# Layer 1's attention in a two-layer gated cross-attention and expert network: the place of a batch's residual and LN statistics on VectorE, and the form of the expert one-hot

## The chip, the core and the metric

The kernel runs on one core of a Trainium2 chip. The core has a matrix engine (TensorE, PE), a vector engine (VectorE, DVE), a scalar engine (ScalarE, ACT), a general engine (GpSimd, POOL) and a queue for transfers (SyncE, SP). Each works through its own list of instructions in order; they wait for each other by semaphores. The metric is the time of one execution on the device in microseconds (us); lower is better.

## The reference

Eight batches of 128 tokens with 512 features pass through two layers, each of a cross-attention to a context and a feed-forward part with experts. The change touches layer 1's attention and the choice of an expert behind it. Cut to that:

```python
# x: (8, 128, 512), after layer 0
q = layernorm(x) @ w_q.T;  k = ctx @ w_k.T;  v = ctx @ w_v.T      # 32 heads of 16, 8 key groups
s = einsum('bghnd,bgsd->bghns', q, k) / 4
s = where(mask, s, finfo.min)
a = softmax(s)
o = einsum('bghns,bgsd->bghnd', a, v) -> (8, 128, 512)
x = x + tanh(g_xattn[1]) * (o @ w_out.T)                          # the residual
# experts: each token takes one of 8
xf = layernorm(x).reshape(-1, 512)
selected = argmax(softmax(xf @ gate_w.T + gate_b))
out = sum_j where(selected == j, xf @ expert_w[j].T + expert_b[j], 0)
x = x + tanh(g_ffn[1]) * out
```

## The kernel before

Layer 0's attention fills the span up to about 735 us and its feed-forward part that up to about 865. Then comes layer 1's attention, up to about 1000. Its heads go through in 16 steps, `k` = 0 to 15, of 16 heads each (`QUADS1`), two steps to a batch. A step's scores are four banks of PSUM wide and are worked on in two halves of 1024 columns.

For one step, each engine does this. **PE**: `scores(k)` (L1856), the transposes of the context rows of step k-2 (`rows_back`, L1892), of the probabilities of step k-1 in two halves (`probs_T`, L1871), and its values (L1884, two halves). **DVE**: for each half, `mask_add` (L1455) adds the mask while it takes the scores from PSUM to SBUF (the score eviction), and `maxima1` (L1462) takes the row maxima; between them `rows` (L1469, L1472) normalises the context rows of step k-2. **POOL**: `shift1` (L810) takes off the maximum of each half. **ACT**: `exp1` (L1092) of each half, the copies of the transposed probabilities (`probs_copy`, L1088), the copy of the context (L1129) and a rounding of a piece of the expert weights (L1068), whose remainder POOL makes (L785).

Beside the steps run the tasks of a finished batch, dealt out by `tasks1(k)`:

- `first` (even k, 4 to 16; batch (k-4)/2): PE turns the context rows (`rows_T`, L1905), ACT and DVE split them into a high and a low part (L1096 and `rowsT_low`, L1479), PE multiplies them with w_out (`rows_out`, L443 to L445), and DVE does `residual1` (L1484): x plus gate times the product, and then by `ln_stats` BN_STATS (L1182), BN_AGGR (L1183) and the variance plus epsilon (L1184). POOL makes the reciprocal root by a power (`ln_power`, L706) and the bias (`norm_bias`, L796), in order ahead of its expert piece and of the shifts of the next step. SP stores x for the expert part.
- `second` (odd k, 5 to 17; batch (k-5)/2): ACT normalises the rows (`norm_rows`, L1101), in order between the two halves of its probability copies. PE transposes them (`norm_T`, L1592), in order behind `probs_T` and ahead of the values; ACT copies them (L1106); PE multiplies with the gate weights (`gate1`, L1922), in order ahead of the next step's scores.
- `third` (even k, 6 to 18; batch (k-6)/2): DVE chooses the expert in six small parts strewn between its other work (`choose`): logits (L1419), top (L1421), its index (L1423), the index as a float (L1425), the one-hot row (L1427), and the running counts (L1429).

The order on every engine is that in which the program is written; no planner moves anything. DVE's order of a step is written out in the loop over `k` near L1490; `residual1(first)` stands there as the last entry, behind `part(5)`. Behind the loop follow batch 7's tasks, the expert tables, the scatter and gather of token rows, and 15 tiles of expert products up to the end of the span.

Of the kernel before, what the change touches and what calls it, by code (L numbers as in the profile page):

```python
# [13 lines left out]
ALU = mybir.AluOpType  # L14
# [9 lines left out]
P = 128  # L24
# [23 lines left out]
NE = 8  # L48
# [18 lines left out]
def program(nc, x, ctxT, mask, g_xattn, g_ffn, Wq, Wk, Wv, Wo, gate0, up_w, down_w, fc1_w, fc2_w,  # L67
            latent_w, ln_gamma, ln_beta, wqT, wkT, wvT, woutT, gate1T, gate1_b, expertT, expert_b, out):
    ctx = ExitStack()
    with ctx:  # L70
        def sb(name, shape, dt=F32):
            return ctx.enter_context(nc.sbuf_tensor(name, shape, dt))
# [21 lines left out]
        iota8 = sb("iota8", [P, NE])  # L94
# [24 lines left out]
        idxf = sb("idxf", [P, 1])  # L119
        oneh = sb("oneh", [P, B, NE])  # L120
# [317 lines left out]
        def f32(ap):  # L438
            return ap.bitcast(F32)
# [33 lines left out]
        def task_bank(b):  # L473
            return bank[7] if b < B - 1 else bank[3]
# [4 lines left out]
        def scores1(k, half):  # L479
            return work[:, k % 2 * 4 + 2 * half:k % 2 * 4 + 2 * half + 2, :]  # L480

        def heads1(ap):
            return ap.rearrange("p a (h t) -> p (a h) t", h=4)
# [7 lines left out]
        def tasks1(k):  # L491
            first = (k - 4) // 2 if k % 2 == 0 and 4 <= k <= QUADS1 else None
            second = (k - 5) // 2 if k % 2 == 1 and 5 <= k <= QUADS1 + 1 else None
            third = (k - 6) // 2 if k % 2 == 0 and 6 <= k <= QUADS1 + 2 else None
            return first, second, third
# [34 lines left out]
        def _(sp):  # L530
# [10 lines left out]
            def load_late(c):  # L541
                src, _, _, dst = mlp_chunk(c)
                load_raw(c, src, dst)
# [620 lines left out]
        def _(dve):  # L1164
# [13 lines left out]
            def ln_stats(t):  # L1178
                b = t % B
                if t < B:  # L1180
                    dve.wait_ge(x_loaded[b], 16)
                link(dve.bn_stats(stats[:, t % 2, :], X[:, b, :]))  # L1182
                link(dve.bn_aggr(meanvar[:, b, :], stats[:, t % 2, :]))  # L1183
                dve.tensor_scalar(vareps[:, b:b + 1], meanvar[:, b, 1:2], LN_EPS, None, ALU.add).then_inc(ln_stat, 1)  # L1184
# [226 lines left out]
            def choose(b, part):  # L1411


                if part == 0:
                    dve.wait_ge(g1_mm, b + 1)
                else:
                    dve.wait_ge(g1_part, CHOICE * b + part)
                if part == 0:
                    done = dve.tensor_tensor(logit1[:, :], task_bank(b)[:, 0:NE], gb1[:, :], ALU.add)  # L1419
                elif part == 1:  # L1420
                    done = dve.max(top1[:, :], logit1[:, :])  # L1421
                elif part == 2:
                    done = dve.max_index(idx1[:, :], top1[:, :], logit1[:, :])  # L1423
                elif part == 3:
                    done = dve.tensor_copy(idxf[:, :], idx1[:, 0:1])  # L1425
                elif part == 4:
                    done = dve.tensor_scalar(oneh[:, b, :], iota8[:, :], idxf[:, :], None, ALU.is_equal)  # L1427
                else:
                    done = dve.tensor_tensor(chosen[:, b + 1, :], chosen[:, b, :], oneh[:, b, :], ALU.add)  # L1429
                done.then_inc(g1_part, 1)  # L1430

            def slots(first, last, rank):
                n = last - first
                sq = scratch[:, 0:n * NE].rearrange("p (b e) -> p b e", b=n)
                link(dve.tensor_tensor(sq, rank.rearrange("p (b e) -> p b e", b=n), oneh[:, first:last, :], ALU.mult))
                link(dve.tensor_reduce(slotf[:, 0:n], sq, AX_X, ALU.add))
                dve.tensor_copy(slot[:, first:last], slotf[:, 0:n]).then_inc(slots_made, 1)

            def expert_low(n):
                c = chunk_of(n)  # L1440
                _, hi, lo = expert_chunk(c)
                dve.wait_ge(ex_hi, n + 1)
                dve.tensor_tensor(lo, raw[:, c % 4, :], f32(hi), ALU.subtract).then_inc(ex_lo, 1)
# [5 lines left out]
            def mask_add(k, half):  # L1449
                dve.wait_ge(s1_mm, k + 1)  # L1450
                if k >= 2:
                    dve.wait_ge(p1_T, 4 * (k - 2) + 2 * half + 2)
                    if half:
                        dve.wait_ge(o1_back, k - 1)
                dve.tensor_tensor(heads1(scores1(k, half)), heads1(PS[:, 2 * half:2 * half + 2, :]),  # L1455
                                  f32(maskr).unsqueeze(1).broadcast_to([P, 8, P]), ALU.add).then_inc(s1_add, 1)

            def maxima1(k, half):
                dve.wait_ge(s1_add, 2 * k + half + 1)
                if k >= 2:  # L1460
                    dve.wait_ge(s1_sub, 2 * (k - 2) + half + 1)
                dve.tensor_reduce(max1[:, k % 2, 8 * half:8 * half + 8], heads1(scores1(k, half)), AX_X, ALU.max).then_inc(s1_max, 1)  # L1462

            def rows(k):
                b, pair = k // 2, k % 2
                dve.wait_ge(o1_back, k + 1)
                if k >= 1:
                    dve.wait_ge(o1_row, k)
                link(dve.reciprocal(rsum1[:, :].unsqueeze(2), out1()[:, :, D1:D1 + 1]))  # L1469
                if pair == 0 and b >= 2:  # L1470
                    dve.wait_ge(g1_mm, b - 1)
                dve.tensor_tensor(hrow[:, b % 2, :].rearrange("p (g h d) -> p h g d", g=G1, h=SLOTS1)[:, 2 * pair:2 * pair + 2],  # L1472
                                  out1()[:, :, 0:D1].rearrange("p (h g) d -> p h g d", h=2),
                                  rsum1[:, :].rearrange("p (h g) -> p h g", h=2).unsqueeze(3).broadcast_to([P, 2, G1, D1]), ALU.mult
                                  ).then_inc(o1_row, 1)

            def rowsT_low(b):
                dve.wait_ge(o1_hi, b + 1)
                dve.tensor_tensor(OT1[:, b % 2, 1], task_bank(b).rearrange("p (k t) -> p k t", k=KT), f32(OT1[:, b % 2, 0]),  # L1479
                                  ALU.subtract).then_inc(o1_lo, 1)  # L1480

            def residual1(b):
                dve.wait_ge(y1_mm, b + 1)
                dve.scalar_tensor_tensor(out=X[:, b, :], in0=task_bank(b), scalar=gate[:, 1:2], in1=X[:, b, :],  # L1484
                                         op0=ALU.mult, op1=ALU.add).then_inc(y1_acc, 1)
                dve.wait_ge(y1_acc, b + 1)
                ln_stats(3 * B + b)

            for k in range(QUADS1 + 3):
                first, second, third = tasks1(k)  # L1490

                def part(n):
                    if third is not None and third < B - 2:
                        choose(third, n)

                if k < QUADS1:
                    mask_add(k, 0)
                part(0)
                if 2 <= k < QUADS1 + 2:
                    rows(k - 2)  # L1500
                part(1)
                if k < QUADS1:
                    maxima1(k, 0)
                part(2)
                if k < QUADS1:
                    mask_add(k, 1)
                part(3)
                if first is not None:
                    rowsT_low(first)
                if k == QUADS1 + 1:  # L1510
                    rowsT_low(B - 1)
                    dve.wait_ge(g1_rank, 1)
                    slots(0, B - 2, bank[2][:, 0:(B - 2) * NE])
                    expert_low(24)
                    expert_low(25)
                part(4)
                if k < QUADS1:
                    maxima1(k, 1)
                part(5)
                if first is not None:  # L1520
                    residual1(first)
                if k == QUADS1 + 1:
                    residual1(B - 1)
            for part in range(CHOICE):
                choose(B - 2, part)
# [6 lines left out]
            for part in range(CHOICE):  # L1532
                choose(B - 1, part)
# [515 lines left out]
```

## Time and profile before

| | us |
|---|---|
| median of 3 runs | 1109.42 (1108.28 to 1112.38) |
| the profiled execution, its own time | 1111.0 |
| its span in the trace | 1109.2 |
| PE busy | 1032.1 (93%) |
| DVE busy | 606.1 (55%) |
| ACT busy | 515.7 (46%) |
| POOL busy | 424.6 (38%) |

The busy shares are means over stages that differ. A window of the trace gives the same for a stretch; a timeline gives an engine's instructions in order, with the idle time ahead of one and what ended it; the chain of waits follows the work that ended last back through the engines, so that time on it is time of the kernel. Times of day in the text are microseconds from the span's start.

### The profile page before, as it was taken

The page shows a single profiled execution, that of the slowest core. Times are in us where ns is not written, and L with a number is a line of the kernel's source. Part 1 is how long each engine was busy: PE and PEld are TensorE (multiplying, and loading weights), DVE is VectorE, ACT ScalarE, POOL GpSimd, SP SyncE. Part 2 cuts the span into 40 slices and gives each one's busy share as a digit, 9 for nine tenths or more (in the row PEclk, how much of TensorE's full clock was granted, in tenths as well). Part 3 has the DMA queues.
Part 4 walks back from the last instruction along what each step waited for, and adds up shares of the span by engine and source line. Part 5 has one row for each costly group of instructions (what it writes and reads, how often), then busy time and mean ns, then how long its engine had stood idle before and what let it go on. Part 6 is the DMA issues. An engine that isn't in the chain of part 4 may idle for free.

```text
span 1109.2 us, 15793 instructions
## 1 busy us (share of the span) xinstructions
PE 1032.1 (93%) x5819; PEld 853.2 (77%) x5819; DVE 606.1 (55%) x1057; ACT 515.7 (46%) x1187; POOL 424.6 (38%) x340
## 2 busy tenths in 40 slices
PE   7999899999999999999999999999999788885397
PEld 5788788888888888888888888777788556663275
DVE  6612345555555555555555557646656688865232
ACT  4322355555555555555555546431243577763231
POOL 2400433333333333333333325526025566655253
PEclk9999999999999999999999999999999899987599
DMA  9736522222222222222222222310012111116220
GB/s 303 237 108 202 169 86 86 86 86 87 86 86 86 86 86 86 88 87 89 90 90 88 82 95 93 95 58 30 1 38 77 39 33 55 49 51 81 43 95 20
DMA packets 84411, 97.93 MB, mean 88 GB/s; under 512 B 12382, under 2 KB 46942, under 8 KB 84336
## 3 DMA queue, kind: packets, MB, share of 16 engines
q1 hardware_dynamic: 81680, 92.70, 27.5%
q0 software_dynamic: 2656, 4.22, 1.2%
q8 instruction: 48, 0.79, 0.3%
q14 instruction: 27, 0.22, 0.1%
HBM read 77.71 MB, written 22.86 MB: 91 GB/s over the span
## 4 chain that ended last, share of the span: by engine, by line
PE 81%; DVE 7%; issue 3%; DMA 3%; ACT 3%; POOL 2%; SPq 0%; POOLq 0%; DVEq 0%; ACTq 0%
PE PS L443 23%; PE PS L444 22%; PE PS L445 22%; PE PS L1697 5%; PE PS L2006 4%; DMA IDT<-tokid,slot 1%; DVE work L1455 1%; PE PS L1871 1%; PE PS L1592 1%; PE PS L1884 1%; DVE max L1462 1%; ACT work L1092 1%; PE PS L1983 1%; POOL work L810 1%; POOL IDT L851 1%
## 5 line engine op out<-in xcount | busy, mean ns | idle before, releaser
L443 PE MATMUL PS<-arena 128*128 128x512 f32 (+1 forms) x1016 | 375.3, 369 | 14.8 <-DVE arena L1176 6.9
L445 PE MATMUL PS<-arena 128*128 128x512 f32 (+1 forms) x1016 | 370.4, 365 | 0.0
L444 PE MATMUL PS<-arena 128*128 128x512 f32 (+1 forms) x1000 | 364.7, 365 | 0.0
L748 POOL TENSOR_TENSOR work<-work,rinv 128x1024 f32<-128x1024 f32 x64 | 121.2, 1894 | 335.9 <-DVE rinv L1278 335.9
L443 PEld LDWEIGHTS PS<-arena 128*128 128x128 f32 x1016 | 193.0, 190 | 53.3 <-issue 10.8
L445 PEld LDWEIGHTS PS<-arena 128*128 128x128 f32 x1016 | 193.0, 190 | 31.1
L444 PEld LDWEIGHTS PS<-arena 128*128 128x128 f32 x1000 | 190.5, 190 | 28.1
L966 ACT ACTIVATE work<-PS,nmax 128x256 f32<-128x256 f32 x256 | 118.9, 470 | 68.4 <-DVE nmax L1262 68.4
L1262 DVE TENSOR_REDUCE nmax<-PS 128x2 f32<-128x512 f32 x128 | 87.7, 686 | 77.3 <-PE PS L445 77.3
L959 ACT CAST arena_end<-PS 128x512 fp32r<-128x512 f32 x64 | 37.5, 586 | 175.9 <-PE PS L445 175.9
L443 PE MATMUL PS<-arena,arena_end 128*128 128x512 f32 x264 | 108.6, 411 | 2.2 <-DVE arena_end L1271 1.5
L444 PE MATMUL PS<-arena,arena_end 128*128 128x512 f32 x264 | 103.3, 391 | 0.0
L445 PE MATMUL PS<-arena,arena_end 128*128 128x512 f32 x264 | 103.2, 391 | 0.0
L753 POOL TENSOR_TENSOR arena<-raw,arena 128x512 fp32r<-128x512 f32 x56 | 72.5, 1295 | 31.5 <-ACT arena L992 31.5
L1293 DVE SCALAR_TENSOR_TENSOR X<-PS,gate,X 128x512 f32<-128x512 f32 x64 | 48.1, 751 | 66.3 <-PE PS L445 66.3
L1287 DVE TENSOR_TENSOR arena<-PS,arena 128x512 fp32r<-128x512 f32 x128 | 81.9, 681 | 1.2 <-ACT arena L981 1.2
L1282 DVE SCALAR_TENSOR_TENSOR arena<-PS,arena 128x512 fp32r<-128x512 f32 x60 | 41.5, 692 | 56.5 <-ACT arena L973 56.5
L810 POOL TENSOR_TENSOR work<-work,max 128x1024 f32<-128x1024 f32 x32 | 60.6, 1897 | 29.8 <-DVE max L1462 29.8
L981 ACT CAST arena<-PS 128x512 fp32r<-128x512 f32 x128 | 68.7, 595 | 0.3 <-PE PS L1697 0.3
L1697 PE MATMUL PS<-ident,work 128*128 128x128 f32 x512 | 66.2, 272 | 0.0
L1697 PEld LDWEIGHTS PS<-ident,work 128*128 128x128 f32 x512 | 59.5, 140 | 7.7
L443 PEld LDWEIGHTS PS<-arena,arena_end 128*128 128x128 f32 x264 | 49.7, 188 | 11.3 <-DVE arena_end L1271 2.0
(164 smaller groups left out, 1339.2 us busy)
## 6 DMA issues: line engine op xcount, KB each, us to landing
arena<-Kscr SPq DMA_DIRECT2D x64, 256.0 KB, 3.0
arena<-Vscr SPq DMA_DIRECT2D x64, 256.0 KB, 2.6
raw<-in_Wq SPq DMA_DIRECT2D x32, 256.0 KB, 3.5
Kscr<-arena SPq DMA_DIRECT2D x32, 256.0 KB, 2.5
Vscr<-arena SPq DMA_DIRECT2D x32, 256.0 KB, 2.8
raw<-in_Wo SPq DMA_DIRECT2D x32, 256.0 KB, 3.5
raw<-in_expertT SPq DMA_DIRECT2D x32, 256.0 KB, 2.7
work<-in_ctxT SPq DMA_DIRECT2D x8, 256.0 KB, 5.6
```

Source lines behind the costliest of these rows:

```text
L443: pe.matmul(acc, w[0], m[0], start=first, stop=False)
L444: pe.matmul(acc, w[0], m[1], start=False, stop=False)
L445: return pe.matmul(acc, w[1], m[0], start=False, stop=last)
L748: pool.tensor_tensor(pr, pr, rinv[:, c % 2, :].unsqueeze(2).broadcast_to([P, QUAD, KEYS]), ALU.mult).then_inc(p_norm, 1)
L753: pool.tensor_tensor(lo, raw[:, (C_STEP + c) % 4, :], f32(hi), ALU.subtract).then_inc(chunk_split, 1)
L810: pool.tensor_tensor(sc, sc, max1[:, k % 2, 8 * half:8 * half + 8].unsqueeze(2).broadcast_to([P, 8, P]), ALU.subtract).then_inc(s1_sub, 1)
L966: e = act.activation(prob[:, c % 2, h * KEYS:(h + 1) * KEYS], bank[h // 2][:, (h % 2) * KEYS:(h % 2 + 1) * KEYS], ACT.Exp, bias=nmax[:, c ...
L981: act.copy(PT[:, 0, k, :], bank[2 + k]).then_inc(pt_hi, 1)
L1262: dve.tensor_reduce(nmax[:, c % 2, 2 * k:2 * k + 2], bank[k].rearrange("p (h t) -> p h t", h=2), AX_X, ALU.max, negate=True).then_inc(s_ma ...
L1287: dve.tensor_tensor(PT[:, 1, k, :], bank[2 + k], f32(PT[:, 0, k, :]), ALU.subtract).then_inc(pt_lo, 1)
L1293: dve.scalar_tensor_tensor(out=X[:, b, :], in0=bank[5], scalar=gate[:, 0:1], in1=X[:, b, :], op0=ALU.mult, op1=ALU.add).then_inc(y_acc, 1)
L1697: mm = pe.transpose(bank[2 + k][:, h * P:(h + 1) * P], prob[:, (c - 1) % 2, h * KEYS + k * P:h * KEYS + (k + 1) * P], ident[:, :])
```

## The change

Two edits, both in DVE's list. `residual1` of a batch goes from the end of an even step to the next step's start, behind the eviction of its first half and ahead of the rest. The one-hot row is made by a TENSOR_TENSOR with the index broadcast over eight elements, where it was a TENSOR_SCALAR with the index as its scalar.

```diff
-                    done = dve.tensor_scalar(oneh[:, b, :], iota8[:, :], idxf[:, :], None, ALU.is_equal)
+                    done = dve.tensor_tensor(oneh[:, b, :], iota8[:, :], idxf[:, :].broadcast_to([P, NE]), ALU.is_equal)
...
                 if k < QUADS1:
                     mask_add(k, 0)
+                if second is not None:
+                    residual1(second)
                 part(0)
                 if 2 <= k < QUADS1 + 2:
                     rows(k - 2)
...
                 part(5)
-                if first is not None:
-                    residual1(first)
                 if k == QUADS1 + 1:
                     residual1(B - 1)
```

The order of DVE's instructions, at the seam between an even step (k = 6, 8, 10, 12 or 14) and the odd one behind it. L1479 to L1429 are the even step's last entries, L1455 the odd step's first eviction, L1469 and L1472 its context rows:

```order
 L1479 TENSOR_TENSOR arena<-PS,arena 128x512
-L1427 TENSOR_SCALAR oneh<-iota,idxf 128x8
+L1427 TENSOR_TENSOR oneh<-iota,idxf 128x8
 L1462 TENSOR_REDUCE max<-work 128x8
 L1429 TENSOR_TENSOR chosen<-chosen,oneh 128x8
+L1455 TENSOR_TENSOR work<-PS,arena 128x1024
 L1484 SCALAR_TENSOR_TENSOR X<-PS,gate,X 128x512
 L1182 BN_STATS stats<-X 128x6
 L1183 BN_AGGR meanvar<-stats 128x2
 L1184 TENSOR_SCALAR vareps<-meanvar 128x1
-L1455 TENSOR_TENSOR work<-PS,arena 128x1024
 L1469 RECIPROCAL rsum<-PS 128x16
```

The eviction has passed the residual and its three statistics. It waits for the odd step's scores; PE makes these behind `rows_out`, for which the residual waits. This is so for batches 0 to 5 (batch 0 at k = 4, where there is no `choose` yet).

The same list at the seam behind step 16, batch 6:

```order
 L1425 CAST idxf<-idx 128x1
 L1479 TENSOR_TENSOR arena<-PS,arena 128x512
-L1427 TENSOR_SCALAR oneh<-iota,idxf 128x8
+L1427 TENSOR_TENSOR oneh<-iota,idxf 128x8
 L1429 TENSOR_TENSOR chosen<-chosen,oneh 128x8
 L1484 SCALAR_TENSOR_TENSOR X<-PS,gate,X 128x512
```

Here nothing moves, since steps 16 and 17 have no scores of their own. The lists of PE, ACT, POOL and SP are the same in both kernels.

## Rows read from the trace of the kernel before

**Rows 1.** The page, part 1: busy us, share of the span, x instructions.
```profile
PE 1032.1 (93%) x5819; PEld 853.2 (77%) x5819; DVE 606.1 (55%) x1057; ACT 515.7 (46%) x1187; POOL 424.6 (38%) x340
```

**Rows 2.** Windows, one pair: us; busy us (x) by engine; granted clock; DMA.
```profile
917.31:933.53 16.22, 14.15 (x152) 10.57 (x155) 14.08 (x25) 11.77 (x19) 10.88 (x9) 1.00 0.16 50
```

**Rows 3.** Chain of waits, one pair of steps: start us, us, what.
```profile
920.59 1.06 PE PS L1871 x8
...
921.79 0.63 PE PS L1592 x4
...
924.41 0.94 PE PS L1856 x20
```

**Rows 4.** DVE timeline: start us, us, line, operation, shapes [idle before <-releaser].
```profile
917.31 0.75 DVE L1484 SCALAR_TENSOR_TENSOR X<-PS,gate,X 128x512 f32<-128x512 f32 x1 [1.03 <-PE PS L445]
...
919.04 0.15 DVE L1184 TENSOR_SCALAR vareps<-meanvar 128x1 f32<-128x1 f32 x1
919.12 1.23 DVE L1455 TENSOR_TENSOR work<-PS,arena 128x1024 f32<-128x1024 f32 x1
920.26 0.25 DVE L1469 RECIPROCAL rsum<-PS 128x16 f32<-128x16 f32 x1
...
923.26 1.22 DVE L1462 TENSOR_REDUCE max<-work 128x8 f32<-128x1024 f32 x1
925.38 1.22 DVE L1455 TENSOR_TENSOR work<-PS,arena 128x1024 f32<-128x1024 f32 x1 [0.89 <-PE PS L1856]
```

**Rows 5.** POOL timeline, same stretch.
```profile
919.27 0.55 POOL L706 TENSOR_TENSOR rb<-vareps,mhalf 128x1 f32<-128x1 f32 x1 [1.08 <-DVE vareps L1184]
919.92 0.27 POOL L796 TENSOR_SCALAR rb<-meanvar,rb 128x1 f32<-128x1 f32 x1
```

**Rows 6.** ACT timeline, same stretch.
```profile
920.82 0.83 ACT L1101 ACTIVATE hrow<-X,rb 128x512 f32<-128x512 f32 x1
```

**Rows 7.** Chain of waits, end of the loop.
```profile
985.77 1.21 DVE max L1462
...
989.44 1.91 POOL work L810
...
991.37 0.02 ACT work L1092
...
994.09 1.94 PE PS L1871 x8
```

**Rows 8.** PE timeline: scores of an odd and of an even step.
```profile
917.77 0.98 PE L1856 MATMUL PS<-arena 32*128 32x256 f32 x24
...
924.34 0.98 PE L1856 MATMUL PS<-arena 32*128 32x256 f32 x24
```

**Rows 9.** ACT timeline, even step.
```profile
928.92 0.59 ACT L1096 CAST arena<-PS 128x512 fp32r<-128x512 f32 x1
```

**Rows 10.** DVE and POOL timelines around the one-hot in the loop.
```profile
914.13 0.97 DVE L1427 TENSOR_SCALAR oneh<-iota,idxf 128x8 f32<-128x8 f32 x1
...
916.14 0.15 DVE L1429 TENSOR_TENSOR chosen<-chosen,oneh 128x8 f32<-128x8 f32 x1
...
913.17 1.89 POOL L810 TENSOR_TENSOR work<-work,max 128x1024 f32<-128x1024 f32 x1
```

**Rows 11.** DVE timeline, one-hot in the tail.
```profile
1021.07 0.23 DVE L1427 TENSOR_SCALAR oneh<-iota,idxf 128x8 f32<-128x8 f32 x1
```

**Rows 12.** L1443 by line (ns minimum/median/maximum), DVE and POOL timelines.
```profile
L1443 DVE TENSOR_TENSOR arena<-raw,arena x8: 669/684/1784, 1006.7 to 1032.6; 128x512 fp32r<-128x512 f32 x8
...
1006.70 2.39 DVE L1443 TENSOR_TENSOR arena<-raw,arena 128x512 fp32r<-128x512 f32 x2
...
1006.71 1.82 POOL L785 TENSOR_TENSOR arena<-raw,arena 128x512 fp32r<-128x512 f32 x1
```

**Rows 13.** Windows with pauses of PE (columns as in rows 2).
```profile
885.10:889.50 4.40, 1.59 (x17) 1.35 (x13) 3.61 (x6) 3.54 (x6) 2.47 (x2) 1.00 0.00 0
992.00:998.90 6.90, 5.86 (x26) 4.02 (x26) 1.45 (x7) 4.09 (x8) 2.50 (x2) 0.51 0.47 103
```

## The prediction

> **What bounds the kernel now.** I read the page first: PE is busy for 93% of a span of 1109.2 us [rows 1], but that is an average over stages with different limits, and the change touches one stage only, layer 1's attention (865 to 1000 us). So I went on to the windows. From the first residual at 901.11 to the sixth at 982.19 the stage repeats itself every 16.22 us, two steps at a time (an even one and an odd one), and in each of the five windows PE is busy for only 14.15 of them, DVE for 14.1 and ACT for 11.8 [rows 2]. No engine is full; what sets 16.22 us is a loop of waits from one engine to the next. That loop is what the chain of waits shows [rows 3]: from the end of the output projection (`rows_out`, which lets the residual start at 917.31 [rows 4]) by PE's values and ACT's exp and copies to PE's probability transposes (L1871), then `norm_T` (L1592), values, `gate1` (L1922) and the next scores (L1856), and only then DVE's first score eviction of the even step at 925.38. The reader is to see that `norm_T`, the work that needs the LN statistics, stands on this chain, and that nothing on PE can pass it.
>
> The second thing to see is how little room the statistics have. DVE runs the residual, BN_STATS, BN_AGGR and the epsilon add from 917.31, and these are done at 919.19 [rows 4]. POOL raises to the power from 919.27 and has the bias at 920.19 [rows 5]. ACT starts the normalisation (L1101) at 920.82, right behind its copies [rows 6]. PE starts `norm_T` at 921.79 [rows 3]. So the bias lay ready for 0.63 us; the hand-over from POOL to ACT itself takes about 0.03 us where ACT is free (989.44 plus 1.91 to 991.37 [rows 7]), which leaves **0.60 us of slack**.
>
> **The change, part by part.** The move first. It takes the residual and its three statistics from the end of an even step and puts them behind the odd step's `mask_add` (L1455), for batches 0 to 5. Batch 6 does not move (no eviction stands between) and batch 7 stays. No wait is added in the code; the new wait is one of order on DVE. The eviction waits for PE's scores, and the residual is now queued behind both the wait and the eviction.
>
> - Gain: the scores of the odd step end at 917.77 + 0.98 = 918.75 [rows 8]. An eviction follows its scores by 0.06 us (925.38 against 924.34 + 0.98 [rows 4, 8]), so it would start at 918.81, where the residual group now holds it to 919.12 [rows 4]. It gains 0.31 us.
> - Loss: the residual starts when the eviction lets DVE go. From one to the next that is 1.14 us (919.12 to 920.26 [rows 4]), so it starts at 918.81 + 1.14 = 919.95 and not at 917.31: **2.64 us later**. Everything it issues comes 2.64 later: the statistics at 921.83, POOL's power and bias (919.27 to 920.19 before) from 921.91 to 922.83.
> - ACT: the normalisation starts at 922.86 in place of 920.82, which is 2.64 less the slack of 0.60. ACT waits idle for it, and its second pair of probability copies, in order behind it (L1088), comes late too, but `values` needs them only behind `norm_T`.
> - PE: `norm_T` 921.79 becomes 923.83. Behind it values, `gate1` and scores follow without a hole, as before, so the scores of the even step start at 924.34 + 2.04 = 926.38. **The pair of steps grows by 2.04 us**, to about 18.26.
>
> What stands beside this path and could be later still? On DVE the rest of the odd step moves by the group's length less the gain: the group takes 917.31 to 919.12, 1.81 us, so the context rows (L1469), both maxima and the second eviction come 1.50 later [rows 4]. The last maximum was done at 924.48 and would be at 925.98, still ahead of the scores at 927.36. POOL's score shifts and ACT's exps behind them slip by 1.5 too. In the even step ACT's copy L1096 (at 928.92 [rows 9]), which DVE's L1479 needs, is due 1.5 later while DVE itself is due 2.04 later, so it has more room than now. SP's stores of X wait for the residual too, but stand in a queue that the raw buffers of the expert weights pace; POOL has one expert split (L785) queued behind the power, which also moves by 2.64 and would end at 924.05, 0.4 us behind the maximum that the first shift waits for; that shift still slips by less than 2.04. I price these at nothing; were the cover gone, the price would be the difference to 2.64, or 0.6 us a pair.
>
> The last moved batch, 5, stands at the end of the loop: there is no scores(16). From 982.19 the chain runs by DVE's eviction and maxima (from 985.77), POOL's shift at 989.44, exp and copies, and not by `norm_T` [rows 7]. There the price is DVE's own slip of 1.81 - 0.31 = 1.50 us.
>
> The one-hot next. In the loop the TENSOR_SCALAR takes 0.97 us, in the tail 0.23 [rows 10, 11]. The difference is POOL: the one-hot at 914.13 ends at 915.10 and POOL's shift, from 913.17 for 1.89, ends at 915.06 [rows 10]. It is held until POOL is done. As a TENSOR_TENSOR of the size of L1429 it costs 0.15 [rows 10], so between nothing and 0.82 us of DVE time goes for each of five batches in the loop. On the path it is worth nothing either way: ahead of it on DVE stands L1479, which PE waits for; behind it is the second maximum, for POOL's shift and ACT's exp, and that exp must wait in order behind ACT's context copy, which waits for `rows_out` and the values; after L1429 DVE waited 1.03 us for `rows_out` [rows 4]. It could hardly cost anything (a two-tensor form of eight elements has nothing longer than the 0.97 of now). In the tail it saves from nothing to 0.06 us, 0.27 from issue to issue against 0.20 for its neighbours; one of the two stands on the chain. I take 0.06.
>
> Is the two-tensor form free of the hold? The trace speaks against it: two expert splits on DVE (L1443, two SBUF inputs) ran at 1006.70 and took 2.39 us, the longest single one 1.78 against a median of 0.68, while POOL's L785 ran from 1006.71 to 1008.53 [rows 12]. The Trainium skill, GPSIMD Engine Reference, Specifications, says the same as a rule: the SBUF interfaces are shared with VectorE, which is in contention "in a 2-port perf mode or with two SBUF inputs". By the rule the new one-hot would be held as the old one was and 0 of the 0.82 us would come; without it all of it would. Rows 12 agree with the rule. The forecast is the same by both, only the fast rival below changes.
>
> **The sum**: 5 x 2.04 + 1.50 - 0.06 = 11.6 us. The profiled execution took 1111.0 us, 1.8 more than its span of 1109.2, so its like would take 1122.6; the median of before is 1109.42, 1.6 below it, and the forecast goes by the median: **1121.0 us**, 1.0% slower.
>
> **The rivals.**
>
> *PE's clock falls in the new pause* (12 in 100). PE now waits 2.2 us before `norm_T` (from 921.65 to 923.83), where it waited 0.14 (920.59 + 1.06 to 921.79 [rows 3]). The granted clock fell to half once near here, from 992.0 to 998.9, behind some short pauses [rows 13]. Price: in it the eight transposes L1871 took 1.94 us against 1.06 [rows 3, 7], and PE was busy for 5.86 us [rows 13]; at the full clock that work takes half, so one such stretch costs at most 2.9 us, and I take 2, since not all of it stands on the chain. In all six that gives 1121 + 12 = 1133; in one to three of them 1123 to 1127. Against it: from 885.1 to 889.5 PE was busy for 1.59 of 4.40 us, two pauses of 1.3 and 1.5 with work between, and the clock stayed full [rows 13]; in the loop it is full throughout [rows 2].
>
> *Smaller slip* (5 in 100): `norm_T` has more room than ACT's queue shows, and DVE's slip of 1.50 sets the pair. 6 x 1.50 = 9.0 gives 1118.4.
>
> *Faster* (3 in 100): the residual isn't urgent at all, and the eviction with its 0.31 and the one-hot with its 0.82 are what the loop waits for. Then 6 x 0.31 + 5 x 0.82 = 6.0 us go: 1103.4. This decides where the bias has over 2.64 us of room before ACT takes it; the rows show 0.63, so it would need the whole of ACT's and PE's order to be slack.
>
> *Nothing to be measured* (4 in 100): the same, with the one-hot still held by POOL: 1.9 us, 1107.5. About 0.5%, 5.5 us, is what a measurement of this kernel can tell from no change.
>
> **How the numbers follow.** The forecast has 76 in 100. Its own spread comes from the clock's phase at 992 (2 us either way, as it may fall elsewhere or not at all) and from the runs of before, 1108.3 to 1112.4: 1118 to 1124. With the smaller slip below and a partial fall of the clock above, the range is 1117 to 1127; outside lie both fast cases, and the clock in every pair. Faster by over 0.5%: 0.03; within: 0.04; slower: 0.93.
>
> **What would show it.** Right: windows from residual to residual of 18.2 to 18.3 us with PE still at 14.15 busy; the first eviction of an odd step 1.5 us after `rows_out`'s end (1.8 now), directly followed by the residual; POOL's L706 and ACT's L1101 idle before, released by DVE and POOL; PE idle about 2.2 us before L1592; the one-hot still near 0.5 to 1 us in the loop. Wrong: windows of 16.2 or less (no loop through `norm_T`), of 17.7 (DVE sets it), or of 20 with a granted clock under 1.00.

## The result, and the profile after

The changed kernel takes 1130.99 us in the median of four runs (1128.93 to 1132.39), against 1110.13 for the kernel before, four runs too: a ratio of 1.0186, 95% interval 1.0160 to 1.0211. That is 1.9% slower, 10 us above the forecast and outside its range. The profiled execution took 1131.3 us with a span of 1129.6.

First the windows from residual to residual (L1484), to be held against [rows 2]. Columns: window, us, busy us (x) of PE, PEld, DVE, ACT and POOL, granted clock, DMA share, GB/s.

```profile
925.77:945.89 20.12, 17.04 (x150) 13.20 (x149) 13.29 (x26) 12.09 (x21) 10.87 (x8) 0.83 0.13 40
945.89:965.65 19.76, 17.02 (x150) 13.58 (x149) 13.28 (x25) 12.17 (x21) 10.87 (x8) 0.83 0.13 41
965.65:983.90 18.25, 14.18 (x151) 10.59 (x149) 13.57 (x25) 11.88 (x21) 10.84 (x8) 1.00 0.17 45
```

There are two kinds of pair. The five run to 18.22, 20.12, 19.76, 18.25 and 20.22 us. The short ones have 14.2 us of PE work, as before, and a full clock: this is the predicted 18.26. The long ones have 17.0 us of PE work on the same instructions, and a mean clock of 0.83. The time is in PE working more slowly.

DVE's timeline at the seam of a long pair shows the move:

```profile
924.63 1.22 DVE L1455 TENSOR_TENSOR work<-PS,arena 128x1024 f32<-128x1024 f32 x1 [3.05 <-PE PS L1856]
925.77 0.74 DVE L1484 SCALAR_TENSOR_TENSOR X<-PS,gate,X 128x512 f32<-128x512 f32 x1
...
927.49 0.15 DVE L1184 TENSOR_SCALAR vareps<-meanvar 128x1 f32<-128x1 f32 x1
```

`rows_out` ends at 923.10, where the chain goes over to the values. The eviction starts 1.53 us behind that, in place of 1.85 before (917.27 to 919.12), and the residual 1.14 behind the eviction. POOL and ACT in the same stretch:

```profile
927.73 0.55 POOL L706 TENSOR_TENSOR rb<-vareps,mhalf 128x1 f32<-128x1 f32 x1 [4.24 <-DVE vareps L1184]
928.38 0.27 POOL L796 TENSOR_SCALAR rb<-meanvar,rb 128x1 f32<-128x1 f32 x1
```

```profile
928.68 0.81 ACT L1101 ACTIVATE hrow<-X,rb 128x512 f32<-128x512 f32 x1 [1.92 <-POOL rb L796]
```

ACT waits 1.92 us for the bias, where the bias had waited for ACT [rows 5, 6]. PE then:

```profile
926.42 1.06 PE L1871 MATMUL PS<-ident,work 128*128 128x128 f32 x8 [0.38 <-ACT late L1088]
929.63 0.63 PE L1592 MATMUL PS<-ident,hrow 128*128 128x128 f32 x4 [2.15 <-ACT hrow L1101]
930.19 1.47 PE L1884 MATMUL PS<-late,V1w 128*32 128x256 f32 x16
931.59 1.88 PE L1922 MATMUL PS<-gw,hrow 128*128 128x8 f32 x8
933.40 1.65 PE L1856 MATMUL PS<-arena 32*128 32x256 f32 x24
```

Here is what the sum of the forecast put at nothing. Behind a pause of 2.15 us, L1922 takes 1.88 us and the scores 1.65, where the scores took 0.98 [rows 8]. The clock of a stretch (columns as above) shows why:

```profile
926.40:929.70 3.30, 1.13 (x9) 0.93 (x10) 3.16 (x8) 1.38 (x3) 1.88 (x3) 1.00 0.00 0
930.70:937.50 6.80, 6.80 (x56) 5.74 (x49) 3.46 (x7) 3.84 (x6) 4.20 (x3) 0.50 0.15 41
```

From 930.7 on PE has the lower of its two clock levels, 1.2 GHz in place of 2.4, for 6.8 us, and is busy for all of it. The same happens at 951.2, 988.8 and 1009.2: behind four of the six pauses.

The 20.4 us between the two traces lie in three places. The attention stage, from the first eviction to batch 6's residual, went from 134.5 us (866.30 to 1000.81) to 149.95 (870.14 to 1020.09): 15.4. The tail behind it went from 108.4 to 109.5: 1.1. The rest, 3.8 us, is lost ahead of the stage, where no instruction differs; 3.5 of it are there already 34 us into the span.

### The profile page after: what moved, and what is told of

It is laid out like the page before. It is cut to its first block, busy times and chain, and to the rows that moved or that the text cites. A ratio compares the mean times of both kernels' runs of the same rounds, so it can differ in the third digit from the quotient of the medians.

```text
span 1129.6 us, 15793 instructions
## 1 busy us (share of the span) xinstructions
PE 1043.1 (92%) x5819; PEld 863.6 (76%) x5819; DVE 603.1 (53%) x1057; ACT 517.1 (46%) x1187; POOL 424.6 (38%) x340
## 3 DMA queue, kind: packets, MB, share of 16 engines
q0 software_dynamic: 2656, 4.22, 1.2%
## 4 chain that ended last, share of the span: by engine, by line
PE 80%; DVE 8%; DMA 3%; issue 3%; POOL 2%; ACT 2%; SPq 1%; POOLq 0%; DVEq 0%; ACTq 0%
PE PS L443 22%; PE PS L444 22%; PE PS L445 22%; PE PS L1697 4%; PE PS L2006 4%; DVE work L1455 2%; PE PS L1856 1%; PE PS L1884 1%; DMA IDT<-tokid,slot 1%; PE PS L1592 1%; PE PS L1922 1%; DVE stats L1182 1%; POOL IDT L851 1%; PE PS L1983 1%; PE PS L1999 1%
## 5 line engine op out<-in xcount | busy, mean ns | idle before, releaser
L1455 DVE TENSOR_TENSOR work<-PS,arena 128x1024 f32<-128x1024 f32 x32 | 39.0, 1218 | 37.4 <-PE PS L1856 37.4
```

## The experiments

### The parts, and a repetition

The one-hot alone:

```diff
-                    done = dve.tensor_scalar(oneh[:, b, :], iota8[:, :], idxf[:, :], None, ALU.is_equal)
+                    done = dve.tensor_tensor(oneh[:, b, :], iota8[:, :], idxf[:, :].broadcast_to([P, NE]), ALU.is_equal)
```

> The kernel before with the TENSOR_TENSOR one-hot alone. Theory 1 (a two-tensor form is held by POOL's shift as the old form was, and the one-hot is off the path): the one-hot in the loop keeps 0.9 to 1.0 us, pairs of steps stay 16.22 us, the time is that of before within 0.2%. Rival (only the scalar form was held): the one-hot takes 0.15 us, the second maximum starts 0.8 us earlier, pairs still 16.22 us. A third way, in which the one-hot costs the 4 us that the changed kernel lost ahead of the attention stage: 1114 us and the first eviction (L1455) near 870 us, not near 866.

Measured: 1111.47 us, ratio 1.0006 (0.9990 to 1.0021), pairs of 16.21 us. DVE's timeline and, behind the dots, POOL's:

```profile
914.54 0.96 DVE L1427 TENSOR_TENSOR oneh<-iota,idxf 128x8 f32<-128x8 f32 x1
...
913.58 1.90 POOL L810 TENSOR_TENSOR work<-work,max 128x1024 f32<-128x1024 f32 x1
```

The two-tensor form of eight elements takes 0.96 us. It ends at 915.50, POOL's shift at 915.48: it is held until POOL is done, as the scalar form was. Where POOL is free it takes 0.16. The price of the hold is 0.8 us. The Trainium skill (GPSIMD Engine Reference, Specifications) states that GpSimd shares its SBUF interfaces with VectorE and that they contend where the VectorE instruction works "with two SBUF inputs". This trace agrees with it. The edit brings nothing: the interval of the ratio holds 1, and so the one-hot did not cost the 4 us of the third case either (the first eviction is at 867.1 us).

The move alone, which is the changed kernel with the old one-hot:

```diff
                     mask_add(k, 0)
+                if second is not None:
+                    residual1(second)
...
-                if first is not None:
-                    residual1(first)
```

> The move of the residual alone. If the move makes all of the loss: 1131 us within 1.5 us, pairs of 18.2 us where TensorE's clock stays full and of about 20 us where it falls. If the one-hot has a part in it: below 1129 us.

Measured: 1129.42 us, ratio 1.0181 (1.0153 to 1.0209), pairs of 18.2, 20.3, 20.2, 19.9 and 18.2 us. The repetition of the changed kernel, below, has 1.0184, within this interval: the move makes all of the loss that can be measured.

The changed kernel once more, with no edit:

> The changed kernel once more, to see what repeats. Theory: the pairs of 18.2 and 20 us repeat, though which pair is long may differ; the first eviction's place (870.1 us, against 866.3 before) is a matter of the loading at the start of the execution and differs from run to run by some us. Rival: 870 us comes back each time, and the 4 us belong to the changed kernel.

Measured: 1130.22 us, ratio 1.0184 (1.0166 to 1.0202). The windows, columns as above:

```profile
922.97:942.93 19.96, 17.01 (x151) 13.38 (x149) 13.28 (x26) 12.13 (x21) 10.87 (x8) 0.83 0.13 40
942.93:961.16 18.23, 14.15 (x151) 10.56 (x149) 13.56 (x25) 11.87 (x21) 10.84 (x8) 1.00 0.15 45
961.16:981.78 20.62, 17.14 (x151) 12.93 (x149) 13.28 (x25) 11.98 (x21) 10.88 (x8) 0.83 0.13 40
```

Long and short pairs come back in another order: the clock fell behind four of the six pauses again, but not the same four. The first eviction is at 867.25, not at 870.14. In the ten other traces it lies between 866.3 and 868.4. So most of the 3.8 us ahead of the stage belongs to that one execution. The stage took 151.1 us here.

### The pause filled

```diff
                 if second is not None:
+                    pe.wait_ge(y1_acc, second + 1)
+                    for n in range(8):
+                        pe.matmul(task_bank(second), hilo(OT1[:, second % 2], n % KT)[0], hilo(wout_r, n % KT)[0],
+                                  start=True, stop=True)
                     norm_T(second)
```

> The changed kernel with eight matmuls of 512 columns (about 1.9 us) on TensorE in the pause before norm_T, into the bank that norm_T then overwrites; they use nothing but time in which TensorE waited. Theory (the pause lets the clock fall to half, and that costs 1.5 to 2 us in most pairs on top of the wait of 2.04): the clock stays full in the loop, every pair is 18.2 to 18.4 us, the time is 5 to 6 us below the changed kernel, about 1125.5. Rival (the long pairs are longer waits for another reason, and the clock falls beside them): pairs of 20 us stay, about 1131 us.

Measured: 1123.79 us, ratio 1.0116 (1.0091 to 1.0141), 6.4 us below the repetition of the changed kernel. All five pairs are 18.23 us. A window, and PE's timeline behind the dots (L1941 is the added work):

```profile
924.05:942.28 18.23, 16.00 (x159) 11.96 (x157) 13.56 (x25) 11.87 (x21) 10.85 (x8) 1.00 0.14 44
...
925.51 2.09 PE L1941 MATMUL PS<-arena 128*128 128x512 f32 x8
927.91 0.63 PE L1592 MATMUL PS<-ident,hrow 128*128 128x128 f32 x4 [0.31 <-ACT hrow L1101]
928.47 1.07 PE L1884 MATMUL PS<-late,V1w 128*32 128x256 f32 x16
929.47 1.06 PE L1922 MATMUL PS<-gw,hrow 128*128 128x8 f32 x8
```

`norm_T` waits for ACT as in the changed kernel. Only TensorE's idle time has gone: 0.31 us of it is left where it was 2.15. The clock stays full in the loop, and L1922 takes 1.06 in place of 1.88. Work that no one needs makes the kernel faster. This tells the two theories apart: the long pairs are the clock, and the short ones, 2.0 us over 16.22, are the wait. The stage took 143.95 us, 7.2 below the repetition. (Behind the last moved batch a pause of 1.54 us is left; the clock stayed full there too.)

### Less of the move

The residual stays at the even step's end, and only the three statistics move (`add1` and `stats1` are the two halves of `residual1`):

```diff
                     mask_add(k, 0)
                 if second is not None:
-                    residual1(second)
+                    stats1(second)
...
                 part(5)
+                if first is not None:
+                    add1(first)
```

> The changed kernel, but only the three LN statistics stand behind the odd step's eviction; the residual itself (0.75 us) stays at the even step's end. Theory: the eviction is still at 1.5 us behind rows_out, the statistics are done 1.86 us later than before instead of 2.64, norm_T 1.26 us later, the pair 17.5 us with the clock full; TensorE's pause is 1.4 us instead of 2.2, so this also shows whether the shorter pause lets the clock fall (then pairs near 19). In all 1119 with the full clock, up to 1128 with falls. Rival (not the statistics but the order of the eviction matters): 18.2 to 20 as in the changed kernel.

Measured: 1119.06 us, ratio 1.0079 (1.0055 to 1.0104), pairs of 17.44 to 17.46 us. A window, and PE's `norm_T` (its line is L1600 here):

```profile
919.57:937.03 17.46, 14.16 (x152) 10.56 (x154) 13.55 (x25) 11.87 (x19) 10.84 (x9) 1.00 0.15 46
...
925.27 0.63 PE L1600 MATMUL PS<-ident,hrow 128*128 128x128 f32 x4 [1.36 <-ACT hrow L1101]
```

The working with the 0.60 us of slack gives 17.48 (16.22 + 1.86 - 0.60), and it is 17.45. Behind the pauses of 1.36 us the clock stayed full in the whole loop. So a late statistic costs what the slack leaves of it, and about 2 us more in a pair in which the clock falls behind the pause.

Batch 2 alone:

```diff
+                if second == 2:
+                    residual1(second)
...
-                if first is not None:
+                if first is not None and first != 2:
                     residual1(first)
```

> The kernel before with the residual of batch 2 alone moved (one-hot as before). Theory: this one pair is 18.26 us if TensorE's clock stays full, about 20 if it falls, and the pair around it starts with an eviction 0.31 us earlier; all others 16.22; 2 to 4 us in all. Rival (a late residual costs only where all are late, since the next pair catches up): the next pair is shorter than 16.22 and little is lost.

Measured: 1115.07 us, ratio 1.0036 (1.0016 to 1.0056). The windows around it (residual to residual):

```profile
918.20:937.05 18.85, 16.79 (x192) 12.66 (x190) 15.23 (x26) 13.81 (x23) 11.70 (x9) 1.00 0.15 43
937.05:954.90 17.85, 14.46 (x111) 10.91 (x113) 12.19 (x24) 9.94 (x17) 10.74 (x8) 0.81 0.16 46
954.90:971.11 16.21, 14.15 (x152) 10.57 (x155) 14.09 (x25) 11.77 (x19) 10.13 (x9) 1.00 0.16 50
```

The first window is long because the moved residual that ends it comes 2.6 us late, the second takes that back. Together they are 36.70 us for 32.44, 4.26 more: 2.04 for the wait and 2.2 for a fall of the clock. The next pair is 16.21 again, so nothing is caught up and nothing is carried on.

### Is norm_T's path the loop?

`gate1` behind the next scores on PE, in the kernel before:

```diff
                 if k < QUADS1:
                     scores(k)
+                if k and tasks1(k - 1)[1] is not None:
+                    gate1(tasks1(k - 1)[1])
...
-                if second is not None:
-                    gate1(second)
```

> The kernel before with gate1 of a batch on TensorE behind the next step's scores, not ahead of them (1.0 us of matmuls). Theory (the pair of 16.22 us is a loop through norm_T, values, gate1 and the even step's scores into DVE's eviction): the scores come 1.0 us earlier, DVE's idle 0.89 us ahead of the even step's eviction goes, the pair is about 15.35 us, the time about 4.5 us below before (1106.5). Rival (the loop's length is set elsewhere, for instance by ACT's exps and copies): pairs stay at 16.2.

Measured: 1111.32 us, ratio 0.9998 (0.9979 to 1.0018), pairs of 16.03 us. The scores came earlier and the idle time ahead of the even step's eviction went, but the pair lost only 0.19 us of the 0.89 expected. This expectation fell: a second loop stands right behind the first. The chain of waits (start us, us, what):

```profile
923.54 1.23 DVE max L1462
...
924.84 1.91 POOL work L810
...
927.73 0.26 ACT arena L1068
...
928.24 0.59 ACT late L1088
...
928.96 1.06 PE PS L1871 x8
930.03 0.57 PE PS L1884 x8
930.60 0.47 PE PS L443
```

It runs through DVE's residual group and both maxima (the second at 923.54), POOL's shift, ACT's exp, rounding and copies, and reaches `rows_out` without `norm_T`. By the 0.19 us that this edit gave, that is all the room it has in the kernel before.

The same edit in the changed kernel:

> The changed kernel with the same gate1 behind the scores. Theory: norm_T still waits 2.04 us longer than before, but 1.0 us of the path behind it is gone: pairs of 17.25 us where the clock stays full and about 19 where it falls, 1120 to 1126 in all. Rival (the residual's lateness is hidden once gate1 is out of the way): pairs near 16.2, 1111.

Measured: 1124.65 us, ratio 1.0135 (1.0094 to 1.0175). Four pairs are 17.85 us and one, in which the clock fell, 19.0; the expected full-clock pair was 17.25. It takes 0.6 more since a third queue binds. POOL's timeline:

```profile
962.28 0.55 POOL L706 TENSOR_TENSOR rb<-vareps,mhalf 128x1 f32<-128x1 f32 x1 [4.51 <-DVE vareps L1184]
...
963.16 1.27 POOL L785 TENSOR_TENSOR arena<-raw,arena 128x512 fp32r<-128x512 f32 x1
964.38 1.90 POOL L810 TENSOR_TENSOR work<-work,max 128x1024 f32<-128x1024 f32 x1
```

The expert piece and the shift stand behind the late power. The prediction priced them at nothing, which is right only while `norm_T` is later still.

### A version that beats both

With `gate1` behind the scores, ACT's order is changed in two places: the rounding of an expert piece ahead of the exps, and in odd steps the context copy too.

```diff
                 if k < QUADS1:
+                    for n in range(*EX_STEPS[k]):
+                        expert_high(n)
+                    if k % 2 and k >= 3:
+                        act.wait_ge(o1_mm, 2 * k)
+                        act.copy(rows1(k - 1), bank[6]).then_inc(o1_copy, 1)
                     exp1(k, 0)
-                if 1 <= k <= QUADS1:
+                if 1 <= k <= QUADS1 and not (k % 2 and k >= 3):
                     act.wait_ge(o1_mm, 2 * k)
                     act.copy(rows1(k - 1), bank[6]).then_inc(o1_copy, 1)
                 if k < QUADS1:
                     exp1(k, 1)
-                for n in range(*EX_STEPS[k]):
-                    expert_high(n)
+                if k >= QUADS1:
+                    for n in range(*EX_STEPS[k]):
+                        expert_high(n)
```

> A try at a version that beats both: the kernel before with gate1 behind the next scores, and on ACT two changes of order: the rounding of an expert piece (L1068) ahead of a step's exps and no longer behind them, and in odd steps the copy of the context (L1129) ahead of the first exp. Theory (with gate1 away, the pair of 16.03 us is a second loop: the residual and the maxima on DVE, POOL's shift, ACT's exp, its rounding and copies, PE's transposes; and DVE waits 0.7 us for the context copy that stands behind an exp): the rounding gives back 0.5 us on ACT and the copy 0.7 us on DVE, so the pair is about 15.5 us and the time 3 to 5 us below before, 0.3 to 0.4%. Rival (a third wait binds at once): pairs at 15.9 to 16.0.

Measured: 1105.09 us, ratio 0.9948 (0.9928 to 0.9967), half a per cent faster than the kernel before. The five pairs of 15.5 us give 3.5 us of it. The stretch behind them, from batch 5's residual to batch 6's, took 15.5 us, against 18.6 in the trace of before, where the clock fell in it, and 16.8 in that of the one-hot alone. A window:

```profile
917.01:932.53 15.52, 13.97 (x152) 10.50 (x156) 13.41 (x25) 11.80 (x19) 10.85 (x9) 1.00 0.20 52
```

The other, without the change of the rounding's place (the first `for` and the last condition left out):

> The same without the change of the rounding's place. Theory: ACT's rounding still stands between the odd step's second exp and the probability copies, so the pair stays near 16.0 us and the time at that of before; then it is the rounding that counts. Rival (the context copy alone counts): 15.5 us here too.

Measured: 1111.01 us, ratio 0.9998 (0.9981 to 1.0015), pairs of 16.03 to 16.05 us. So the rounding is what held the second loop, once `gate1` was off the first. Whether `gate1` and the rounding would do without the copy's change was not tried.

## Why the prediction was wrong, point by point

- **The loop through `norm_T` and its slack: right.** Forecast 2.04 us a pair and 18.26 in all; 18.22 and 18.25 in the changed kernel where the clock held, 18.23 five times with the pause filled. With the statistics alone the same working gives 17.48, measured 17.45.
- **The gain: right.** The eviction of an odd step comes 1.53 us behind `rows_out`. It brought 0.3 us and buys nothing, since the maxima behind it are later.
- **What stands beside the path: right for this change, though thinner than told.** DVE's and POOL's slips stayed hidden, but the second loop had 0.19 us of room in the kernel before, which the prediction did not see.
- **The one-hot: right on the time, wrong on its length in the changed kernel.** Held by POOL, off the path, no change in time. But the sign named for it, 0.5 to 1 us in the loop, was seen only without the move (0.96 us). In the changed kernel the row takes 0.43, 0.15, 0.15, 0.44 and 0.16 us, since POOL's shift ends sooner behind its start.
- **The clock: here it failed.** The sum put a fall of the clock in the new pause at nothing. The prediction saw the pause of 2.2 us (2.15 measured), priced a fall at 2 us, and gave the case 12 in 100. The price was about right: long pairs are 1.5 to 2.4 us over 18.23, and filling the pause gave 6.4 us back. The chance was wrong. It rested on two rows. One was the loop of before at a full clock [rows 2], which had no such pause ahead of `norm_T`. The other was a window, 885.1 to 889.5, where PE was busy for 1.59 of 4.40 us at a full clock [rows 13]. But that window held two pauses of 1.34 and 1.46 us with work between, and the new pause is 2.15 in one piece, longer than any that this stage of before had shown at a full clock. Two falls of before should have weighed as signs. One is that at 992, behind a pause of no more than 1.33 us. The other was overlooked: the stage opens with a pause of 4.22 us, and the clock is at half from 869.0 to 879.2 (PE's timeline and a window, in the kernel before):

```profile
869.97 1.65 PE L1856 MATMUL PS<-arena 32*128 32x256 f32 x24 [4.22 <-DVE work L1455]
...
869.00:879.20 10.20, 7.97 (x68) 5.62 (x72) 6.93 (x6) 6.03 (x9) 9.71 (x6) 0.50 0.17 51
```

  What was measured is the rival's case with falls in four pauses of six: its line from 1121 to 1133 passes 1129 there. Without the falls, in the filled kernel, the distance to before is 12.6 us (1123.79 against 1111.21, the ratio's interval being 10 to 16 us), where the sum had 11.6.
- **The end of the loop, 1.50 us**: it cannot be told by itself. Before, the clock fell there too (992.0), and in the filled kernel it did not; the stage grew by 9.4 us there and by 15.4 to 16.6 with the falls, against the 11.7 of the sum. In the kernel with the one-hot alone the fall at the end of the loop lasted 3.4 us in place of 6.8, and the stage took 132.3 us; against that the filled kernel's stage is 11.7 us longer. How much the 3.4 us of fall still hide in it is open.

The rest of the distance: the tail took 1.1 us more than in the trace of before. In the other kernels, none of which edits it beyond the one-hot, it took from 1.0 us less (the version that beats both) to 1.9 us more (batch 2 alone), so 1.1 is no sign of the change.

## What to carry to other kernels

Before moving a step behind another engine's wait, count who waits for what the step issues: here 0.31 us of an earlier eviction was paid for with 2.64 us of later statistics, of which the queue of ACT hid only 0.60. Then look at the pause that the move leaves on TensorE: where the loop had none of its length before, rows at a full clock say little about it, and the lower clock is to be priced as a likely case and not as a rare one. And a loop of waits rarely stands alone: taking 1 us out of it gave 0.19, until the second loop, 0.19 behind, was opened too.

## What the runs showed of the hardware

Behind a pause of TensorE of 2.15 us ahead of `norm_T` the clock fell to half in four of six places in each of three traces (the changed kernel twice, and the move alone), and which four differed from trace to trace. It fell in two of six in the changed kernel with `gate1` behind the scores, and in the one place of batch 2 alone. In or just behind the pause of 4.22 us that opens the stage it fell in all twelve traces. Behind the pauses of 1.36 us, with the statistics alone moved, it never fell.

The length of the pause does not decide it alone. PE's timelines from the end of the loop, first in the kernel before, then in the one with `gate1` and the context copy moved, and a window of the latter:

```profile
990.58 0.66 PE L1892 MATMUL PS<-ident,work 128*128 128x128 f32 x4 [1.33 <-ACT work L1129]
...
993.95 1.06 PE L1874 MATMUL PS<-ident,work 128*128 128x128 f32 x8 [2.45 <-ACT late L1088]
...
991.50:1001.00 9.50, 5.86 (x40) 3.75 (x40) 3.20 (x9) 5.87 (x11) 3.98 (x6) 1.00 0.31 83
```

In the first the clock fell at 992, behind a pause of 1.33 us; in the second it stayed full through one of 2.45 us, and through five of 1.56 in the loop. What decides was not settled. A fall lasted 6.8 us, in some places 3.4. In the loop one of 6.8 cost a pair 1.5 to 2.4 us, and one of 3.4 cost 1.2 (19.0 against 17.85).

A VectorE instruction with two SBUF inputs waited for the end of POOL's running TENSOR_TENSOR even at eight elements: 0.96 us in place of 0.16.
